# Local attention with one Abs_reciprocal_sqrt in place of Ln and Exp, and three steps of its pipeline moved by a quarter

## Chip, cores, metric

One core of one Trainium2 chip. The metric is the device time of one execution in microseconds; lower is better.

## What is computed

The program is a stack of four layers on x of shape (16, 256, 128), each `x = x + s * silu(g)` with s from a mixer and g from a second network. The change touches the second network of the first layer, a local-attention transformer of depth 2. Each of its two layers runs this attention (8 heads of 64, windows of 64 tokens; each row of 256 tokens is on its own here):

```python
h = shift_token(x)                       # second half of the channels comes from the token before
q, k, v = split(h @ wqkv)                # 8 heads of 64
q = l2norm(q) * qs;  k = l2norm(k) * ksc # t / max(||t||, 1e-12)
q, k = rotary_xpos(q, k)
sim = einsum(q * 8, k_of_own_and_previous_window), masked to 0 <= i - j <= 64
o = softmax(sim) @ v
x = x + o @ wo
```

A layer norm and a gated feed-forward with gelu follow. All data is float32.

## The kernel before

Data lies as 128 channels x 4096 tokens (16 rows of 256 tokens). The program is a sequence of stages, each a block in which the engines run their own instruction lists against each other with semaphores. `local_attention` (line 628) is such a stage and runs twice.

It is a pipeline over the 16 rows, written by `rows_pipeline` (line 598). Step i of an engine's list works on several rows at once: row i in lag 0, row i-1 in lag 1, and so on to row i-5. Steps 0 to 5 are written out, steps 6 to 14 are a hardware loop of three turns of three steps, steps 15 to 20 are written out. Each step has four quarters, x = 0 to 3. `live(i, lag)` says whether a row stands in that lag. Names with `la_` are this stage's tiles; s.la_... are its semaphores.

What happens to a row r, by lag:

- Lag 0 (step r). TensorE: `product(x)`, one per quarter (L711), queries of both token halves in x=0,1 and keys in x=2,3, into PSUM bank 0. ScalarE: the square of it (L883). VectorE: `rotate` (L962 to L964) and the sum of squares (L968). GpSimd: the sum tc of the two rotated parts (L694). The input of the product, hs, is the row with its lower 64 channels shifted by a token; `shift_in` on GpSimd (L674, L676) copies it one step ahead.
- Lag 1. At x=0 `inverse_norms` on VectorE: clamp of the sums of squares (L947); ScalarE makes y1 = vc^-0.5 of the 128x32 values (L867 and L869); VectorE refines it with three small operations (L949 to L951). Then GpSimd scales tc by it (L687), TensorE transposes (`columns_of`, L720, bank 1), ScalarE copies to QK (L878).
- Lag 2. TensorE: `project_values` (L785), two products of hs with wv, into bank 2; ScalarE copies them to V (L888). `scores` (L733) with masks, and VectorE's row maxima (L927, L928).
- Lag 3 and 4. Scores again with the keys on the partitions, minus the maxima (`keyed`, `keyed_masks`), ScalarE's Exp of them (L863), TensorE's `values` (L776 to L778) into bank 3, VectorE's `divide` (L916, L919).
- Lag 4. `turn` transposes the divided output in two halves into bank 2 (L797); ScalarE copies to oT (L893).
- Lag 5. `output` (L805, bank 1) at x=0, and VectorE adds the residual (L976).

Order within quarter x=0 of a step, as the lists have it: TensorE runs scores, keyed, their masks, columns_of, product(0), project_values, values, output. ScalarE runs the Exp, then Ln and Exp of the inverse norms, the QK copy, the square, the V copy. VectorE runs inverse_norms, divide, maximum, the negated maxima, rotate. An engine executes its list in order, so what stands behind a wait waits too. `values` of a quarter waits for the divide of the quarter before in its list (`la_divided`), as both use bank 3.

hs, QK and V have NS = 3 slots. shift_in(i+1) writes the slot from which project_values of row i-2 reads, hence its wait for `la_vprod`. Bank 2 is shared by project_values and turn; la_vread and la_turned count its readers.

The same program uses ScalarE's Abs_reciprocal_sqrt in `layer_norm` (L273) and `rms_norm` (L361), and Exp in three other attention stages (L1245). ScalarE's function tables are loaded by instructions that the compiler places (ACT_TABLE_LOAD in the trace); the preload at L851 names a set by hand.

Of the kernel before, what the change touches and what calls it, by code (L numbers as in the profile page):

```python
# [13 lines left out]
ACT = mybir.ActivationFunctionType  # L14
# [5 lines left out]
P = 128  # L20
# [8 lines left out]
H8, D64 = 8, 64  # L29
# [149 lines left out]
def at_least(eng, sem, value):  # L179

    if isinstance(value, int) and value <= 0:
        return
    eng.wait_ge(sem, value)
# [414 lines left out]
def rows_pipeline(eng, step, tail, slots):  # L598


    first = 6
    last = first + (B - 1 - first) // slots * slots
    for i in range(first):
        step(i, i % slots)
    with eng.Fori(first // slots, last // slots) as turn:
        for n in range(slots):
            step(turn * slots + n, n)
    for i in range(last, B + tail):
        step(i, i % slots)


def done(i, lag):

    return min(max(i - lag + 1, 0), B) if isinstance(i, int) else i - lag + 1


def live(i, lag):

    return not isinstance(i, int) or 0 <= i - lag < B
# [8 lines left out]
def local_attention(k, layer, w, rope, X0, Yd):  # L628

    nc, s, ps = k.nc, k.s, k.ps  # L630
    row0 = layer * B
    W65 = D64 + 1
    NS = 3
    HP8 = LA_PAIRS
    with ExitStack() as ctx:
        sb = lambda n, shape, dt=F32: ctx.enter_context(nc.sbuf_tensor(f"la{layer}_{n}", shape, dt))
# [3 lines left out]
        V = sb("v", [P, NS, 2, H8, W65])  # L640
# [4 lines left out]
        qn = sb("qn", [P, 2, TILE])  # L645
        ss = sb("ss", [P, 4, H8])
        vc = sb("vc", [P, 4, H8])
        lv = sb("lv", [P, 4, H8])
        y1 = sb("y1", [P, 4, H8])
        y2 = sb("y2", [P, 4, H8])  # L650
        rn = sb("rn", [P, 4, H8])
# [10 lines left out]
        heads = lambda v: v.rearrange("p (h d) -> p h d", d=D64)  # L662

        @block.gpsimd
        def _(pool):
            nc.gpsimd.memset(V[:, :, :, :, D64:W65], 1.0).then_inc(s.la_init, 1)
            nc.gpsimd.memset(m2[:], 0.0).then_inc(s.la_init, 1)
            nc.gpsimd.memset(pr[:], 0.0).then_inc(s.la_init, 1)
            pool.wait_ge(s.la_init, 4 * layer + 3)
            nc.gpsimd.memset(hs[64:128, :, 0:1], 0.0).then_inc(s.la_init, 1)  # L670
            pool.wait_ge(s.la_init, 4 * (layer + 1))

            def shift_in(r, n):
                nc.gpsimd.tensor_copy(hs[0:64, n, :], X0[0:64, bass.ds(r * L, L)]).then_inc(s.la_shifted, 1)  # L674
                pool.wait_ge(s.la_shifted, 2 * (row0 + r) + 1)
                nc.gpsimd.tensor_copy(hs[64:128, n, 1:L], X0[64:128, bass.ds(r * L, L - 1)]).then_inc(s.la_shifted, 1)  # L676
                pool.wait_ge(s.la_shifted, 2 * (row0 + r + 1))
            shift_in(0, 0)

            def step(i, n):  # L680
                for x in range(4):
                    if live(i, 1):
                        u = 4 * (row0 + i - 1) + x
                        if x == 0:
                            pool.wait_ge(s.la_norm, 3 * (row0 + i))
                        at_least(pool, s.la_qkt, u - 1)
                        nc.gpsimd.tensor_tensor(heads(qn[:, x % 2, :]), heads(tc[:, x, :]),  # L687
                                                rn[:, x, :].unsqueeze(2).to_broadcast([P, H8, D64]), ALU.mult
                                                ).then_inc(s.la_qn, 1)
                        pool.wait_ge(s.la_qn, u + 1)  # L690
                    if live(i, 0):
                        u = 4 * (row0 + i) + x
                        pool.wait_ge(s.la_rot, u + 1)
                        nc.gpsimd.tensor_tensor(tc[:, x, :], ta[:, x % 2, :], tb[:, x % 2, :], ALU.add).then_inc(s.la_tc, 1)  # L694
                        pool.wait_ge(s.la_tc, u + 1)
                    if live(i, -1) and x == 2:
                        if live(i, 2):
                            pool.wait_ge(s.la_vprod, 2 * (row0 + i - 1))
                        shift_in(i + 1, (n + 1) % NS)
            rows_pipeline(pool, step, 5, NS)  # L700

        @block.tensor
        def _(pe):
# [75 lines left out]
                m.then_inc(s.la_attended, 1)  # L779

            def project_values(i, n, t):
                at_least(pe, s.la_turned, 2 * (row0 + done(i - 1, 4)))
                at_least(pe, s.la_vread, 2 * (row0 + i - 2) + t)
                pe.nop(nofuse=True)
                nc.tensor.matmul(ps[:, 2, :], hs[:, n, t * P:(t + 1) * P], w("wv"), start=True, stop=True  # L785
                                 ).then_inc(s.la_vprod, 1)

            def turn(i, half):
                b = row0 + i - 4
                pe.wait_ge(s.la_divided, 4 * b + 2 * (half + 1))  # L790
                at_least(pe, s.la_vread, 2 * (row0 + done(i, 2)))
                at_least(pe, s.la_turned, 2 * b + half)
                pe.nop(nofuse=True)
                for c in range(2):
                    for q in range(2):
                        at = c * L + q * P
                        m = nc.tensor.transpose(ps[:, 2, at:at + P], ot[:, q, 2 * half + c, :], k.cf("identf"))  # L797
                m.then_inc(s.la_turn, 1)
# [18 lines left out]
            def step(i, n):  # L817
                for x in range(4):
                    row2, row3 = 2 + (x < 1), 3 + (x < 2)
                    if live(i, row2):  # L820
                        scores(i - row2, (n - row2) % NS, (x - 1) % 4)
                    if live(i, row3):
                        keyed(i - row3, (n - row3) % NS, (x - 2) % 4)
                        keyed_masks()
                    if live(i, row2):
                        score_masks()
                    row1 = 1 + (x < 1)
                    if live(i, row1):
                        if x == 1:
                            at_least(pe, s.la_stored, row0 + done(i, 5))  # L830
                        if x == 2:
                            at_least(pe, s.la_mt, row0 + done(i, 3))
                        columns_of(i - row1, (x - 1) % 4)
                    if live(i, 0):
                        product(i, n, x)
                    if live(i, 2) and x in (0, 1):
                        project_values(i, (n - 2) % NS, x)
                    if live(i, 4) and x in (2, 3):
                        turn(i, x - 2)
                    row = 3 + (x < 3)  # L840
                    if live(i, row):
                        values(i - row, (n - row) % NS, (x - 3) % 4)
                    if live(i, 5) and x == 0:
                        output(i)
                    if live(i, 3) and x == 1:
                        shifts(i)
# [1 line left out]

        @block.scalar
        def _(act):  # L850
            nc.scalar.preload_act_table_set("natural_log_exp_and_others")  # L851
            act.wait_ge(s.la_init, 4 * (layer + 1))

            def step(i, n):
                b = row0 + i
                for x in range(4):
# [7 lines left out]
                                             ).then_inc(s.la_prob, 1)  # L864
                    if live(i, 1) and x == 0:
                        act.wait_ge(s.la_clamped, b)
                        nc.scalar.activation(lv[:], vc[:], ACT.Ln).then_inc(s.la_ln, 1)  # L867
                        act.wait_ge(s.la_ln, b)
                        nc.scalar.activation(y1[:], lv[:], ACT.Exp, scale=-0.5).then_inc(s.la_rsqrt, 1)  # L869
                    row1 = 1 + (x < 1)  # L870
                    if live(i, row1):
                        p = (x - 1) % 4
# [4 lines left out]
                        t = p % 2  # L877
                        nc.scalar.copy(QK[:, nr, p // 2, :, t * P:(t + 1) * P], ps[:, 1, :].rearrange("p (c t) -> p c t", t=P)  # L878
                                       ).then_inc(s.la_qk, 1)
                    if live(i, 0):  # L880
                        act.wait_ge(s.la_product, 4 * b + x + 1)
                        at_least(act, s.la_ss, 4 * b + x - 1)
                        nc.scalar.activation(sq[:, x % 2, :], ps[:, 0, :], ACT.Square).then_inc(s.la_squared, 1)  # L883
                    if live(i, 2) and x in (0, 1):
                        act.wait_ge(s.la_vprod, 2 * (b - 2) + x + 1)
                        if live(i, 2 + NS):
                            at_least(act, s.la_attended, HP8 * (b - 1 - NS))
                        nc.scalar.copy(V[:, (n - 2) % NS, x, :, 0:D64], heads(ps[:, 2, :])).then_inc(s.la_vread, 1)  # L888
                    if live(i, 4) and x in (2, 3):
                        c = 2 * (x - 2)  # L890
                        act.wait_ge(s.la_turn, 2 * (b - 4) + x - 1)
                        at_least(act, s.la_out, b - 4)
                        nc.scalar.copy(oT[:, c:c + 2, :].rearrange("p c t -> p (c t)"), ps[:, 2, :]).then_inc(s.la_turned, 1)  # L893
                    if live(i, 3) and x == 1:
# [1052 lines left out]
class Signals:  # L1947


    def __init__(self, new):  # L1950
# [63 lines left out]
        self.la_rot = new("la_rot")  # L2014
        self.la_tc = new("la_tc")
        self.la_clamped = new("la_clamped")
        self.la_ln = new("la_ln")
        self.la_rsqrt = new("la_rsqrt")
        self.la_norm = new("la_norm")
        self.la_qn = new("la_qn")  # L2020
# [317 lines left out]
```

## Time and profile before

| | |
|---|---|
| median of 3 runs | 2861.19 us (2857.78 to 2866.0) |
| the profiled execution | 2866.0 us |
| its span | 2864.2 us |
| granted TensorE clock, mean | 0.892 |
| busy share of the span: PE, PEld, DVE, ACT, POOL | 80%, 51%, 54%, 38%, 22% |
| local attention, first run | about 218 to 635 us |
| local attention, second run | about 737 to 1156 us |

PE is TensorE's matmuls, PEld its weight loads, DVE VectorE, ACT ScalarE, POOL GpSimd. Busy shares are averages over stages with different limits. In the rows of the timeline the columns are start (us from the span's start), duration (us), engine, line, operation, output and input tile, shape, how many were merged; in brackets the idle time of the engine before it and what ended that. Matmuls overlap, so the distance of two starts tells more than a duration. The granted clock is given as a share of 2.4 GHz.

### The profile page before, as it was taken

The numbers are of one execution on the slowest core, as the hardware profiler recorded it, in microseconds if no ns is written. First come the engines' busy times: TensorE is split into PE (matmuls) and PEld (weight loads), VectorE is DVE, ScalarE is ACT, GpSimd is POOL, SyncE is SP. The second block draws the span as 40 slices with busy tenths as digits, with TensorE's granted clock in tenths as the row PEclk, the third lists the DMA queues.
The fourth block names the chain that finished last, engine by engine and source line by source line (L and its number), as shares of the span: only waits on it lengthen the run. The fifth ranks groups of instructions, "written<-read, shape, count | busy, mean of one in ns | idle before, by whom it ended". The sixth has DMA issues, their size and how long they took to land. (4 is left out here: it accounts for less than half of the span.)

```text
span 2864.2 us, 54204 instructions
## 1 busy us (share of the span) xinstructions
PE 2288.3 (80%) x18107; PEld 1471.6 (51%) x18108; DVE 1534.7 (54%) x5386; ACT 1077.9 (38%) x1788; POOL 636.7 (22%) x689
## 2 busy tenths in 40 slices
PE   4486999997799999774887548258886867999997
PEld 1133777773277778332444236224553314777774
DVE  4546666635566664445776213157774164665563
ACT  5533444433244443333555312124554340333233
POOL 0205444400344441011100220421110022221110
PEclk8798999999899999786999879669999865998898
DMA  2000000000000000002222310212220003333330
GB/s 111 0 0 1 1 1 0 1 1 0 0 1 1 0 0 1 0 4 63 80 72 63 145 53 21 63 33 74 71 75 19 34 0 110 94 112 90 93 95 31
DMA packets 81242, 115.84 MB, mean 40 GB/s; under 512 B 10352, under 2 KB 67184, under 8 KB 77720
## 3 DMA queue, kind: packets, MB, share of 16 engines
q1 hardware_dynamic: 79024, 109.48, 12.5%
q0 software_dynamic: 2048, 4.20, 0.5%
q8 instruction: 93, 1.52, 0.2%
q14 instruction: 77, 0.63, 0.1%
HBM read 69.70 MB, written 42.86 MB: 39 GB/s over the span
## 5 line engine op out<-in xcount | busy, mean ns | idle before, releaser
L1245 ACT ACTIVATE at_pr<-ps 128x768 f32<-128x768 f32 x384 | 311.7, 812 | 503.0 <-PE ps L1181 502.9
L1287 DVE CUSTOM_DVE_ANT_0 at_junk<-ps,conf 128x128 f32<-128x128 f32 x768 | 220.1, 287 | 237.7 <-PE ps L1163 218.4
L1289 DVE CUSTOM_DVE_ANT_0 at_junk<-ps,conf 128x256 f32<-128x256 f32 x768 | 321.5, 419 | 0.0
L1163 PE MATMUL ps<-at_ks,at_qs 40*128 40x128 f32 (+5 forms) x2048 | 224.0, 322 | 71.9 <-DMA at_ks<-scratch_alibi 27.3
L1175 PE MATMUL ps<-at_qs,at_ks 41*128 41x256 f32 (+5 forms) x2048 | 198.1, 292 | 60.6 <-ACT at_pr L1245 29.8
L694 POOL TENSOR_TENSOR la_tc<-la_ta,la_tb 128x512 f32<-128x512 f32 x128 | 162.1, 1266 | 309.5 <-DVE la_tb L964 309.2
L863 ACT ACTIVATE la_pr<-ps 128x640 f32<-128x640 f32 x128 | 90.1, 704 | 345.2 <-PE ps L763 345.2
L1175 PEld LDWEIGHTS ps<-at_qs,at_ks 41*128 41x128 f32 (+2 forms) x2048 | 141.2, 145 | 107.2 <-ACT at_pr L1245 55.4
L1163 PEld LDWEIGHTS ps<-at_ks,at_qs 40*128 40x128 f32 (+2 forms) x2048 | 105.8, 152 | 161.9 <-DVE at_m L1289 56.8
L1196 PE MATMUL ps<-at_pr,at_v 128*32 128x256 f32 (+1 forms) x3072 | 171.9, 335 | 16.3 <-issue 15.4
L711 PE MATMUL ps<-w_l0f,la_hs 128*128 128x512 f32 x256 | 145.2, 651 | 28.3 <-DVE la_tb L964 19.6
L1181 PE MATMUL ps<-cast 128*128 128x128 bf16 x1536 | 154.9, 224 | 0.0
L687 POOL TENSOR_TENSOR la_qn<-la_tc,la_rn 128x512 f32<-128x512 f32 x128 | 133.4, 1042 | 86.6 <-DVE la_rn L951 44.4
L1537 POOL TENSOR_TENSOR at_parts<-at_ta,at_tb 128x512 f32<-128x512 f32 x64 | 81.3, 1270 | 319.1 <-DVE at_tb L1527 319.1
L962 DVE TENSOR_TENSOR la_ta<-ps,la_tab 128x512 f32<-128x512 f32 x128 | 88.5, 692 | 116.9 <-ACT la_sq L883 116.9
L1196 PEld LDWEIGHTS ps<-at_pr,at_v 128*32 128x32 f32 x3072 | 91.8, 110 | 88.9 <-issue 51.9
L1181 PEld LDWEIGHTS ps<-cast 128*128 128x128 bf16 x1536 | 88.1, 98 | 57.3 <-issue 42.7
L733 PE MATMUL ps<-la_qk 64*128 64x128 f32 (+1 forms) x1024 | 104.9, 323 | 3.7 <-DVE la_nm L928 3.0
L927 DVE TENSOR_REDUCE la_nm<-ps 128x2 f32<-128x256 f32 x128 | 54.2, 424 | 90.8 <-PE ps L740 90.7
L776 PEld LDWEIGHTS ps<-la_v,la_pr 128*128 128x128 f32 x512 | 79.9, 191 | 43.2 <-issue 35.5
L883 ACT ACTIVATE la_sq<-ps 128x512 f32<-128x512 f32 x128 | 76.4, 597 | 62.0 <-PE ps L711 60.6
L776 PE MATMUL ps<-la_v,la_pr 128*128 128x65 f32 x512 | 94.8, 267 | 6.0 <-DVE la_ot L919 2.9
(308 smaller groups left out, 4930.3 us busy)
## 6 DMA issues: line engine op xcount, KB each, us to landing
scratch_latent<-at_parts SPq DMA_DIRECT2D x32, 640.0 KB, 4.8
at_qs<-scratch_latent SPq DMA_DIRECT2D x32, 320.0 KB
at_ks<-scratch_latent SPq DMA_DIRECT2D x32, 320.0 KB
scratch_alibi<-at_parts SPq DMA_DIRECT2D x32, 192.0 KB, 2.3
at_ks<-scratch_alibi SPq DMA_DIRECT2D x192, 32.0 KB
scratch_rope<-at_parts SPq DMA_DIRECT2D x32, 192.0 KB, 2.3
at_ks<-scratch_rope SPq DMA_DIRECT2D x192, 32.0 KB
moe_weights<-in_moe SPq DMA_DIRECT2D x1, 4096.0 KB, 20.7
```

Of the source, the lines that this page charges most:

```text
L687: nc.gpsimd.tensor_tensor(heads(qn[:, x % 2, :]), heads(tc[:, x, :]), rn[:, x, :].unsqueeze(2).to_broadcast([P, H8, D64]), ALU.mult).then_ ...
L694: nc.gpsimd.tensor_tensor(tc[:, x, :], ta[:, x % 2, :], tb[:, x % 2, :], ALU.add).then_inc(s.la_tc, 1)
L711: nc.tensor.matmul(ps[:, 0, :], hs[:, n, t * P:(t + 1) * P], w("wq" if p < 2 else "wk"), start=True, stop=True).then_inc(s.la_product, 1)
L733: nc.tensor.matmul(ps[:, 4 + e, cols:cols + hi - lo], q[:, first:first + P], kk[:, lo:hi], start=(cols == 0), stop=False, skip_group_check ...
L776: nc.tensor.matmul(ps[:, 3, o0:o0 + W65], p[:, P:2 * P], V[:, n, 0, h, :], start=True, stop=True)
L1163: m = nc.tensor.matmul(o[:, cols:cols + keys], q[:, block_q:block_q + P], kk[:, 0:keys], start=True, stop=True)
L1175: nc.tensor.matmul(ps[:, 6 + e, cols:cols + L - first], kk[:, keys:keys + P], q[:, first:L], start=(cols == 0), stop=False, skip_group_che ...
L1181: m = nc.tensor.matmul(ps[:, 6 + e, cols:cols + P], k.cb("ident"), k.cb("causal_k"), start=False, stop=(cols > 0), skip_group_check=True)
L1196: m = nc.tensor.matmul(o, V[:, n, q, 4 * half + j, 24 * slot:24 * slot + 32], pr[:, x % RING, e, cols:cols + L - first], start=(q == 0 and ...
L1245: nc.scalar.activation(pr[:, p % RING, :, :], ps[:, 6:8, 0:384], ACT.Exp, scale=scale).then_inc(s.at_prob, 1)
L1287: nc.vector.tensor_tensor_reduce(junk[:, x % 2, e, 0:P], ps[:, m + e, 0:P], k.cf("late")[:, P:2 * P], 1.0, BIG, ALU.add, ALU.max, m2[:, r, ...
L1289: last_max = nc.vector.tensor_tensor_reduce(junk[:, x % 2, e, P:3 * P], ps[:, m + e, P:3 * P], k.cf("late"), 1.0, BIG, ALU.add, ALU.max, m ...
```

## The change

In `local_attention`: the inverse norm's y1 comes from one activation with Abs_reciprocal_sqrt of vc, where Ln and Exp with scale -0.5 stood; the tile lv, the semaphore la_ln and the preload of a table set go. `shift_in` moves from quarter 2 to quarter 3 of its step. `project_values` runs in quarters 0 and 2 where it ran in 0 and 1, and `turn` in 1 and 3 where it ran in 2 and 3, with the waits that order them in bank 2.

```diff
-        lv = sb("lv", [P, 4, H8])
...
-                    if live(i, -1) and x == 2:
+                    if live(i, -1) and x == 3:
                         if live(i, 2):
                             pool.wait_ge(s.la_vprod, 2 * (row0 + i - 1))
                         shift_in(i + 1, (n + 1) % NS)
...
             def project_values(i, n, t):
-                at_least(pe, s.la_turned, 2 * (row0 + done(i - 1, 4)))
-                at_least(pe, s.la_vread, 2 * (row0 + i - 2) + t)
+                at_least(pe, s.la_turned, 2 * (row0 + done(i - 1, 4)) + (1 if t and live(i, 4) else 0))
...
             def turn(i, half):
                 b = row0 + i - 4
                 pe.wait_ge(s.la_divided, 4 * b + 2 * (half + 1))
-                at_least(pe, s.la_vread, 2 * (row0 + done(i, 2)))
+                at_least(pe, s.la_vread, 2 * (row0 + done(i - 1, 2)) + (half + 1 if live(i, 2) else 0))
...
-                    if live(i, 2) and x in (0, 1):
-                        project_values(i, (n - 2) % NS, x)
-                    if live(i, 4) and x in (2, 3):
-                        turn(i, x - 2)
+                    if live(i, 2) and x in (0, 2):
+                        project_values(i, (n - 2) % NS, x // 2)
+                    if live(i, 4) and x in (1, 3):
+                        turn(i, x // 2)
...
-            nc.scalar.preload_act_table_set("natural_log_exp_and_others")
             act.wait_ge(s.la_init, 4 * (layer + 1))
...
                     if live(i, 1) and x == 0:
                         act.wait_ge(s.la_clamped, b)
-                        nc.scalar.activation(lv[:], vc[:], ACT.Ln).then_inc(s.la_ln, 1)
-                        act.wait_ge(s.la_ln, b)
-                        nc.scalar.activation(y1[:], lv[:], ACT.Exp, scale=-0.5).then_inc(s.la_rsqrt, 1)
+                        nc.scalar.activation(y1[:], vc[:], ACT.Abs_reciprocal_sqrt).then_inc(s.la_rsqrt, 1)
...
-                    if live(i, 2) and x in (0, 1):
-                        act.wait_ge(s.la_vprod, 2 * (b - 2) + x + 1)
+                    if live(i, 2) and x in (0, 2):
+                        act.wait_ge(s.la_vprod, 2 * (b - 2) + x // 2 + 1)
...
-                    if live(i, 4) and x in (2, 3):
-                        c = 2 * (x - 2)
-                        act.wait_ge(s.la_turn, 2 * (b - 4) + x - 1)
+                    if live(i, 4) and x in (1, 3):
+                        c = x - 1
+                        act.wait_ge(s.la_turn, 2 * (b - 4) + x // 2 + 1)
...
-        self.la_ln = new("la_ln")
```

## Rows read from the trace of the kernel before

**Rows 1.** Windows: PE, PEld, DVE, ACT, POOL busy (instructions), clock, DMA share, GB/s.

```profile
220.00:240.00 20.00, 10.03 (x10) 2.30 (x10) 9.19 (x20) 3.37 (x7) 6.49 (x8) 0.53 0.00 0
...
331.60:355.30 23.70, 23.57 (x208) 18.60 (x207) 15.38 (x40) 10.21 (x20) 10.02 (x10) 1.00 0.01 2
```

**Rows 2.** Timeline of step 9, quarter x=0, by engine, and the next step's start.

```profile
402.30 0.70 ACT L863 ACTIVATE la_pr<-ps 128x640 f32<-128x640 f32 x1 [2.55 <-PE ps L763]
402.90 0.22 ACT L867 ACTIVATE la_lv<-la_vc 128x32 f32<-128x32 f32 x1
403.15 0.23 ACT L869 ACTIVATE la_y<-la_lv 128x32 f32<-128x32 f32 x1
...
404.65 0.58 ACT L888 COPY la_v<-ps 128x512 f32<-128x512 f32 x1 [0.18 <-PE ps L785]
410.03 0.70 ACT L863 ACTIVATE la_pr<-ps 128x640 f32<-128x640 f32 x1 [4.80 <-PE ps L763]
...
403.41 0.19 DVE L949 TENSOR_TENSOR la_y<-la_y 128x32 f32<-128x32 f32 x1 [1.37 <-ACT la_y L869]
...
404.29 0.42 DVE L919 TENSOR_TENSOR la_ot<-ps,la_rec 128x256 f32<-128x256 f32 x1
...
402.73 1.02 PE L711 MATMUL ps<-w_l0f,la_hs 128*128 128x512 f32 x2
403.59 1.02 PE L785 MATMUL ps<-w_l0f,la_hs 128*128 128x512 f32 x2
...
404.76 0.30 PEld L776 LDWEIGHTS ps<-la_v,la_pr 128*128 128x128 f32 x2 [0.98 <-DVE la_ot L919]
```

**Rows 3.** Timeline of ScalarE: table loads in layer_norm and in another attention.

```profile
642.53 1.28 ACT L273 ACT_TABLE_LOAD   x1
643.82 0.69 ACT L273 ACTIVATE ln_rs<-ps,eps 128x512 f32<-128x512 f32 x1
...
1344.22 1.28 ACT L1245 ACT_TABLE_LOAD   x1
1346.42 0.81 ACT L1245 ACTIVATE at_pr<-ps 128x768 f32<-128x768 f32 x1 [0.92 <-PE ps L1181]
```

**Rows 4.** Timeline of GpSimd in quarters 2 and 3 of step 9, and TensorE's next product.

```profile
420.94 0.39 POOL L674 COPY la_hs<-xn 64x256 f32 x1 [0.26 <-POOL la_tc L694]
421.49 0.40 POOL L676 COPY la_hs<-xn 64x255 f32 x1 [0.16 <-POOL la_hs L674]
...
424.53 1.27 POOL L694 TENSOR_TENSOR la_tc<-la_ta,la_tb 128x512 f32<-128x512 f32 x1 [1.52 <-DVE la_tb L964]
...
426.52 1.02 PE L711 MATMUL ps<-w_l0f,la_hs 128*128 128x512 f32 x2
```

**Rows 5.** Timeline of the filling steps: ScalarE's first square, product starts, one sum.

```profile
222.72 0.60 ACT L883 ACTIVATE la_sq<-ps 128x512 f32<-128x512 f32 x1 [3.51 <-PE ps L711]
...
233.16 2.07 PE L711 MATMUL ps<-w_l0f,la_hs 128*128 128x512 f32 x2 [2.07 <-DVE la_tb L964]
237.40 2.05 PE L711 MATMUL ps<-w_l0f,la_hs 128*128 128x512 f32 x2 [2.17 <-DVE la_tb L964]
...
242.11 1.92 PE L711 MATMUL ps<-w_l0f,la_hs 128*128 128x512 f32 x2
...
253.68 1.10 PE L711 MATMUL ps<-w_l0f,la_hs 128*128 128x512 f32 x2 [0.20 <-DVE la_tb L964]
...
257.96 1.07 PE L711 MATMUL ps<-w_l0f,la_hs 128*128 128x512 f32 x2
...
261.30 1.02 PE L711 MATMUL ps<-w_l0f,la_hs 128*128 128x512 f32 x2
...
268.40 1.02 PE L711 MATMUL ps<-w_l0f,la_hs 128*128 128x512 f32 x2
...
273.18 1.12 PE L711 MATMUL ps<-w_l0f,la_hs 128*128 128x512 f32 x2 [0.22 <-DVE la_tb L964]
...
267.87 1.27 POOL L694 TENSOR_TENSOR la_tc<-la_ta,la_tb 128x512 f32<-128x512 f32 x1
```

More of the change, by code:

```diff
@@ L883, in step @@
                         nc.scalar.activation(sq[:, x % 2, :], ps[:, 0, :], ACT.Square).then_inc(s.la_squared, 1)
-                    if live(i, 2) and x in (0, 1):
-                        act.wait_ge(s.la_vprod, 2 * (b - 2) + x + 1)
+                    if live(i, 2) and x in (0, 2):
+                        act.wait_ge(s.la_vprod, 2 * (b - 2) + x // 2 + 1)
                         if live(i, 2 + NS):
                             at_least(act, s.la_attended, HP8 * (b - 1 - NS))
-                        nc.scalar.copy(V[:, (n - 2) % NS, x, :, 0:D64], heads(ps[:, 2, :])).then_inc(s.la_vread, 1)
-                    if live(i, 4) and x in (2, 3):
-                        c = 2 * (x - 2)
-                        act.wait_ge(s.la_turn, 2 * (b - 4) + x - 1)
+                        nc.scalar.copy(V[:, (n - 2) % NS, x // 2, :, 0:D64], heads(ps[:, 2, :])).then_inc(s.la_vread, 1)
+                    if live(i, 4) and x in (1, 3):
+                        c = x - 1
+                        act.wait_ge(s.la_turn, 2 * (b - 4) + x // 2 + 1)
                         at_least(act, s.la_out, b - 4)
```

## The prediction

> **What bounds the kernel now.** The edits lie in local_attention, which runs twice; the rest keeps its instructions. I read the page first: span 2864.2 us in a run of 2866.0, TensorE busy 80%, ScalarE 38%. These are averages over a dozen stages, so next I read busy time by stretch [rows 1]. In the full part of the pipeline (331.6 to 355.3 us, one step) TensorE is busy for 23.57 of 23.70 us at clock 1.00, ScalarE for 10.21. Here TensorE sets the pace, and what delays TensorE counts in full. In the filling part (220 to 240 us) it is busy for 10.03 of 20 us at clock 0.53, so mostly at the lower level, 1.2 GHz; there a chain through all engines sets the pace.
>
> Then the timeline of one step, engine by engine [rows 2]. A step lasts from one query product of quarter x=0 to the next: 402.73 to 426.52, 23.8 us. The reader should see one chain in quarter x=0. ScalarE ends the Exp of the probabilities at 402.30 + 0.70 = 403.00. Ln and the second Exp follow, done at 403.15 + 0.23 = 403.38. VectorE, which has waited 1.37 us, starts at 403.41 on the inverse norms; reciprocal and divide stand behind them in its program, and the divide ends at 404.29 + 0.42 = 404.71. TensorE's weight load for the values product (L776) has waited 0.98 us for that and starts at 404.76. Its matmul before is the second half of L785: the pair starts at 403.59 and takes 0.86 (the distance from 402.73 to 403.59 for a like pair), so ends at 404.45. TensorE loses 0.3 us. So the inverse norm's result on ScalarE is on the path already: each us that it comes later is a us on the step, and coming earlier can bring at most 0.3.
>
> **The change, part by part.**
>
> *Ln and Exp become one Abs_reciprocal_sqrt.* The Ln (0.22 us) goes. The new function's duration on this tile isn't in the trace: the 128x32 row has 0.23 [rows 2], the 128x512 one of the same function 0.69 [rows 3]; the tile is the small one, I take 0.23. Without more this would be 0.25 us earlier per step. But Exp and Abs_reciprocal_sqrt don't seem to share a table set: behind a stage with the set of Ln and Exp, layer_norm loads a table before its Abs_reciprocal_sqrt, and behind norms the attention stages load one for Exp [rows 3]. The two functions alternate within each step, so I expect two loads per step wherever both run, at 1.28 us each. The load stands ahead of the wait for data: it ran at 1344.22, and the Exp that needs it then still waited 0.92 us, until 1346.42.
>
> The load for Exp: ScalarE's last work of x=0 is the copy at 404.65, and its next Exp had an idle of 4.80 us before it [rows 2]. 1.28 us fit. Cost nothing; without that cover it would be 1.28 per step. The load for the reciprocal root can start only behind the Exp of x=0: the next activation starts 1.29 behind the load's start (643.82 against 642.53), so the result comes at 403.00 + 1.29 + 0.23 = 404.52 instead of 403.38: 1.14 later. No cover. The divide, the values product and all of TensorE behind it are 1.14 late. Queued behind the load on ScalarE are the copy of the transposed keys, the square and the V copy; their readers (the output product, the rotation, the products of x=1) stand behind the values product or the divide in their engines' programs and move with them.
>
> Steps: Exp at x=0 runs from step 4, the reciprocal root in steps 1 to 16, both in 4 to 16: 13 steps. The load of step 1 comes right behind the last square of step 0, ahead of a wait for the clamp that VectorE computes after its last rotation, and none is needed again before the first Exp in step 3 at x=2. 13 x 1.14 = 14.8 us per layer. The Trainium skill, page "ScalarE: Activation LUTs", section "What ACT_TABLE_LOAD costs", puts a switch at about 2.66 us, load and drain. The trace does not agree: from load to next activation the row has 1.29 us [rows 3]. By the page's figure a step would be 2.51 later and the sum 36 us higher.
>
> *The removed preload.* Behind it ScalarE idled 3.51 us until its first square at 222.72 [rows 5]: nothing gained.
>
> *shift_in moves from x=2 to x=3.* It is two copies on GpSimd with a wait after each, 420.94 to 421.49 + 0.40, and 0.26 us between the sum before and the first: 1.21 us [rows 4]. In x=3 they stand behind the sum tc, which waits for VectorE's rotation: 424.53 + 1.27 = 425.80, plus 1.21 = 427.01. The query product of the next step, which needs both, starts at 426.52 now. It becomes about 0.5 us late, and with it the V projection behind it, which then ends at 404.45 + 0.5 = 404.95 on the scale of [rows 2]. The values product waits for the divide until 404.71 + 1.14 = 405.85. So this lateness lies within the other: nothing in the 13 steps. If the table loads weren't there it would cost: values at 405.0 instead of 404.76, about 0.25 per step.
>
> While the pipeline fills, nothing covers it. Now product(0) of steps 1 and 2 starts with the sum tc, at 237.40 and 253.68 [rows 5]; it would start after it: 1.27 + 1.21 + 0.05 = 2.5 us later. Part comes back, since the inverse norms run during the wait and no longer hold the rotation of x=0. From product to product an unhindered quarter takes 4.24 us at the half clock (233.16 to 237.40) and 3.34 at the full one (257.96 to 261.30); from product(0) to product(1) are 4.71 us in step 1, 4.28 in step 2, 4.78 in step 3. So 0.47, 0.94 and 1.44 come back: +2.0 in step 1, +1.6 in step 2. In step 3 the sum at 267.87 ends at 269.14, the copies 1.21 later at 270.35, product 2.0 late; and since shift_in no longer stands in front of the scaling in x=2, the sum itself comes some 0.25 sooner: +1.75, less 1.44, is 0.3. Together 3.9 us per layer, an estimate from these rows.
>
> *V projection from x=0,1 to x=0,2, turn from x=2,3 to x=1,3.* The same instructions change place in a TensorE that is full in each of these quarters. The divide that turn needs in x=1 is VectorE's first or second work of that quarter and turn TensorE's fourth. At most the 0.13 us per step that TensorE isn't busy could come of it; at worst TensorE waits for a copy of ScalarE (0.58, row 404.65), 15 us in all. The fullness of TensorE is nearer; I take 0.
>
> **Sum.** 2 x (14.8 + 3.9) = 37.4. From the profiled execution's 2866.0: 2903.4. That run is 4.8 above the median of 2861.2, so against the median 2898.6, rounded 2899.
>
> **Rivals.**
> - *The waits add up.* If the late product holds the values too, or TensorE stays at the half clock for some quarters more while filling (0.53 in [rows 1]; there a product pair takes 2.05 instead of 1.02), then 2 x 13 x 0.5 = 13 or 2 x 4 x 1.0 = 8 come on top, or a wait for a copy, 15: 2907 to 2920.
> - *The load costs more than its row*: between full instructions it holds ScalarE for as long again, 1.29 us more on each of 26 steps, 34: 2933. The rows speak against it (643.82 against 642.53), but they have one load per stage, none in a loop. The Exp's load would still fit in 4.80. By the figure of the Trainium skill's page named above it would be 1.37 more per step: an estimate of 2935.
> - *No loads*: the set that Exp gets here holds Abs_reciprocal_sqrt. No row excludes it strictly. Then 0.25 less from ScalarE, but the late product takes its place: 2 x (13 x 0.25 + 3.9) = 14: 2875, still slower.
> - *Not slower.* One mechanism: ScalarE's result at x=0 comes earlier instead of later, the gap before L776 closes, 0.25 per step. It decides if the new load doesn't stand between Exp and reciprocal root, and the first product isn't later than that 0.25. Then 2861 - 6.5 = 2855, and with the filling steps' 7.8 about 2863. That the change does not do what it says would look the same. Even at the best the gap of 0.3 us x 26 = 8 us bounds any gain.
>
> **Chances.** Forecast (2890 to 2906) 0.70; adding up 0.14; drain 0.04; no loads 0.06; not slower 0.06. Range 2875 to 2918: it leaves out the drain, the tail of adding up and most of not slower. A difference under 0.3% (8.6 us) can't be told from none. Slower 0.94; same 0.05; faster 0.01.
>
> **What would show it.** 56 table loads more in local attention (28 per layer), less two at the preload; a load of 1.28 us between the Exp and the reciprocal root of x=0; VectorE waiting about 2.5 us instead of 1.37 before L949; steps of 24.9 us instead of 23.7; ahead of the Exp of x=1 a load within idle time; product(0) of steps 1 and 2 waiting for GpSimd's second copy. I am wrong if no load stands there, if the step is under 24.5, or if it is over 25.3 because the product's lateness adds to the load.

## The result

| | before | changed |
|---|---|---|
| median | 2862.40 us (2857.78 to 2866.0, 4 runs) | 2909.49 us (2901.69 to 2917.51, 4 runs) |
| the profiled execution | 2866.0 us | 2911.34 us |
| its span | 2864.2 us | 2909.5 us |
| granted clock, mean | 0.892 | 0.885 |

The changed kernel is slower by 1.7%: ratio 1.0172, 95% interval 1.0141 to 1.0204, 47 us between the medians. The forecast was 2899 with a range of 2875 to 2918.

The profile after. First the page's line of busy times: ScalarE has 60.7 us more than before, TensorE's instructions are the same in number.

```profile
PE 2305.2 (79%) x18107; PEld 1476.4 (51%) x18108; DVE 1535.6 (53%) x5386; ACT 1138.6 (39%) x1810; POOL 637.8 (22%) x689
```

The windows by part of the pipeline, first of the kernel before, then of the changed one (columns as in [rows 1]). The first two lines of each are the filling steps 0 to 3 of the two layers, the next two run from the first product of step 4 to that of step 15, and the last two on to the end of the stage.

```profile
220.85:286.08 65.23, 47.29 (x247) 24.27 (x247) 42.55 (x94) 21.27 (x41) 35.90 (x36) 0.79 0.00 1
739.57:804.71 65.14, 47.44 (x246) 24.32 (x247) 42.56 (x94) 21.27 (x41) 35.87 (x36) 0.79 0.00 1
286.08:545.05 258.97, 257.55 (x2261) 204.25 (x2260) 168.54 (x439) 112.41 (x210) 110.25 (x110) 1.00 0.00 1
804.71:1063.71 259.00, 257.52 (x2260) 204.20 (x2259) 168.43 (x439) 112.43 (x210) 110.24 (x110) 1.00 0.00 1
545.05:634.93 89.88, 85.81 (x794) 71.91 (x792) 37.34 (x107) 30.50 (x55) 13.40 (x12) 1.00 0.01 1
1063.71:1155.84 92.13, 88.07 (x794) 73.31 (x792) 37.33 (x107) 30.51 (x55) 13.40 (x12) 0.97 0.01 1
```

```profile
219.09:292.29 73.20, 52.27 (x247) 25.83 (x247) 43.21 (x94) 24.31 (x41) 35.95 (x36) 0.70 0.00 1
763.56:835.00 71.44, 49.07 (x247) 24.85 (x247) 43.22 (x94) 24.29 (x41) 35.93 (x36) 0.77 0.00 1
292.29:563.75 271.46, 260.41 (x2259) 204.49 (x2259) 168.45 (x439) 136.62 (x221) 110.45 (x110) 1.00 0.00 1
835.00:1106.56 271.56, 260.41 (x2259) 204.53 (x2259) 168.35 (x439) 136.69 (x221) 110.47 (x110) 1.00 0.00 1
563.75:657.80 94.05, 87.77 (x792) 73.09 (x792) 37.33 (x107) 34.59 (x56) 13.43 (x12) 0.97 0.00 1
1106.56:1200.67 94.11, 87.85 (x792) 73.19 (x792) 37.32 (x107) 34.56 (x56) 13.43 (x12) 0.97 0.01 1
```

All of the difference lies here: 8.0 + 6.3 us in the filling, 12.5 + 12.6 in the full part, 4.2 + 2.0 at the end, 45.5 in sum, and the spans differ by 45.3. That the two agree so well is partly chance: outside these stages both executions took 2034 us, but the profiled executions of the kernels below, which have the same instructions there, took 2026 to 2043. The full part has 11 steps between those two products, so a step costs 1.14 us more.

Where a step loses it shows in the timeline of step 8, quarter x=0, which answers to [rows 2] and [rows 4]: first ScalarE, then VectorE, GpSimd and TensorE.

```profile
389.37 1.28 ACT L864 ACT_TABLE_LOAD   x1
390.66 0.23 ACT L864 ACTIVATE la_y<-la_vc 128x32 f32<-128x32 f32 x1
...
393.94 1.28 ACT L860 ACT_TABLE_LOAD   x1 [1.56 <-PE ps L777]
397.50 0.71 ACT L860 ACTIVATE la_pr<-ps 128x640 f32<-128x640 f32 x1 [2.27 <-PE ps L762]
...
390.93 0.19 DVE L944 TENSOR_TENSOR la_y<-la_y 128x32 f32<-128x32 f32 x1 [2.45 <-ACT la_y L864]
...
391.77 0.42 DVE L914 TENSOR_TENSOR la_ot<-ps,la_rec 128x256 f32<-128x256 f32 x1
...
389.24 0.40 POOL L675 COPY la_hs<-xn 64x255 f32 x1 [0.17 <-POOL la_hs L673]
...
389.78 1.12 PE L710 MATMUL ps<-w_l0f,la_hs 128*128 128x512 f32 x2 [0.45 <-POOL la_hs L675]
390.73 1.02 PE L783 MATMUL ps<-w_l0f,la_hs 128*128 128x512 f32 x2
392.34 0.41 PE L775 MATMUL ps<-la_v,la_pr 128*128 128x65 f32 x2 [0.58 <-DVE la_ot L914]
```

A load stands between the Exp and the reciprocal root, and the root begins 1.29 us behind the load's start. VectorE waits 2.45 us where it waited 1.37 in [rows 2]. TensorE waits twice: 0.45 us for GpSimd's second copy ahead of the first product, then 0.58 for the divide. The second wait ends last. The first lies within what the second would have cost anyway: e1 and e9 below, which do not have the first wait, have 1.3 us ahead of the values products and steps of the same length wherever the clock stays up. The load for the next Exp lies in idle time: the Exp still waited 2.27 us behind it. It didn't start right behind the V copy, though, but after a wait of its own (for the values products).

The loads at L864 are those for the root: 28, or 14 in each layer (columns: duration min, median, max in ns, first and last start in us). There are as many for Exp. In all the trace has 88 loads against 34, so 54 more: 56 less the two of the preload.

```profile
L864 ACT ACT_TABLE_LOAD  x28: 1283/1283/1283, 234.4 to 1131.1; - x28
```

The filling steps, which answer to [rows 5]: the last product of step 0, then product starts of steps 1, 2 and 3, the last product of step 3 and the first of step 4.

```profile
231.68 2.07 PE L710 MATMUL ps<-w_l0f,la_hs 128*128 128x512 f32 x2 [2.07 <-DVE la_tb L959]
238.15 2.08 PE L710 MATMUL ps<-w_l0f,la_hs 128*128 128x512 f32 x2 [4.40 <-POOL la_hs L675]
242.30 2.07 PE L710 MATMUL ps<-w_l0f,la_hs 128*128 128x512 f32 x2 [1.22 <-DVE la_tb L959]
...
257.06 2.07 PE L710 MATMUL ps<-w_l0f,la_hs 128*128 128x512 f32 x2 [2.76 <-POOL la_hs L675]
261.86 1.02 PE L710 MATMUL ps<-w_l0f,la_hs 128*128 128x512 f32 x2
...
273.76 2.08 PE L710 MATMUL ps<-w_l0f,la_hs 128*128 128x512 f32 x2 [2.35 <-POOL la_hs L675]
278.74 1.02 PE L710 MATMUL ps<-w_l0f,la_hs 128*128 128x512 f32 x2
...
286.86 1.02 PE L710 MATMUL ps<-w_l0f,la_hs 128*128 128x512 f32 x2
292.29 1.12 PE L710 MATMUL ps<-w_l0f,la_hs 128*128 128x512 f32 x2 [0.59 <-POOL la_hs L675]
```

The last two of these in the kernel before:

```profile
281.40 1.02 PE L711 MATMUL ps<-w_l0f,la_hs 128*128 128x512 f32 x2
286.08 1.02 PE L711 MATMUL ps<-w_l0f,la_hs 128*128 128x512 f32 x2
```

Product(0) of each step, step 4 included, waits for GpSimd's copies. And it still runs at the lower level of the clock (a pair in 2.07 us) in steps 2 and 3, where the kernel before had 1.10 and 1.02.

### The profile page after: what moved, and what is told of

It reads as the page before. It is cut to its first block and busy times, and to the rows that moved or that the text cites. A ratio compares the mean times of both kernels' runs of the same rounds, so it can differ in the third digit from the quotient of the medians.

```text
span 2909.5 us, 54198 instructions
## 1 busy us (share of the span) xinstructions
PE 2305.2 (79%) x18107; PEld 1476.4 (51%) x18108; DVE 1535.6 (53%) x5386; ACT 1138.6 (39%) x1810; POOL 637.8 (22%) x689
## 5 line engine op out<-in xcount | busy, mean ns | idle before, releaser
L710 PE MATMUL ps<-w_l0f,la_hs 128*128 128x512 f32 x256 | 152.5, 680 | 54.4 <-POOL la_hs L675 36.3
```

Of the source, the lines that this page charges most:

```text
L710: nc.tensor.matmul(ps[:, 0, :], hs[:, n, t * P:(t + 1) * P], w("wq" if p < 2 else "wk"), start=True, stop=True).then_inc(s.la_product, 1)
```

## The experiments

Ten kernels. "Step" is the mean from the first product of step 4 to that of step 15, divided by 11, in both layers. Step 4 is shorter than the others, so the mean lies some 0.15 us under the typical step. "Filling" is steps 0 to 3 of each layer. Both are read from the profiled execution. Each ratio is to executions of the kernel before from the same series of runs, so ratios compare better across kernels than medians do.

| kernel | median us | ratio to before (95%) | filling us | step us |
|---|---|---|---|---|
| before | 2862 to 2868 | 1 | 65.2, 65.1 | 23.54 |
| changed | 2909.5 | 1.0172 (1.0141 to 1.0204) | 73.2, 71.4 | 24.68 |
| e1: root only | 2913.6 | 1.0169 (1.0142 to 1.0196) | 66.7, 65.9 | 25.16, 25.31 |
| e2: moves only | 2883.2 | 1.0065 (1.0039 to 1.0091) | 73.3, 71.5 | 23.81 |
| e3: shift_in only | 2886.5 | 1.0072 (1.0048 to 1.0096) | 73.2, 71.6 | 23.80 |
| e4: changed, shift_in early while filling | 2904.5 | 1.0137 (1.011 to 1.0164) | 67.3, 68.1 | 24.68 |
| e8: root and shift_in | 2910.9 | 1.0147 (1.0129 to 1.0166) | 73.2, 73.4 | 24.68 |
| e9: changed, shift_in early | 2912.2 | 1.0150 (1.0126 to 1.0174) | 63.8, 64.4 | 25.30, 25.31 |
| e5: changed, root ahead of Exp | 2885.3 | 1.0062 (1.0044 to 1.0079) | 73.3, 74.0 | 23.81 |
| e10: e1, root ahead of Exp | 2858.7 | 0.9961 (0.9944 to 0.9977) | 66.0, 65.9 | 23.17 |
| e6: before, Ln and Exp ahead of Exp | 2853.5 | 0.9952 (0.9934 to 0.997) | 64.6, 65.0 | 23.18 |
| e11: e6 with V projection and turn moved | 2856.7 | 0.9962 (0.9943 to 0.9981) | 67.0, 67.9 | 23.18 |

### e1: the reciprocal root alone

```diff
-            nc.scalar.preload_act_table_set("natural_log_exp_and_others")
...
-                        nc.scalar.activation(lv[:], vc[:], ACT.Ln).then_inc(s.la_ln, 1)
-                        act.wait_ge(s.la_ln, b)
-                        nc.scalar.activation(y1[:], lv[:], ACT.Exp, scale=-0.5).then_inc(s.la_rsqrt, 1)
+                        nc.scalar.activation(y1[:], vc[:], ACT.Abs_reciprocal_sqrt).then_inc(s.la_rsqrt, 1)
```

> Only the activation is changed: Abs_reciprocal_sqrt for Ln and Exp, preload out; shift_in, V projection and turn stay where they were. Theory (the load between Exp and root is exposed in 13 steps per layer at 1.14 us each): steps of 24.8 us, filling steps as before, 30 us more than before, ratio 1.010. Rival (loads hidden, the moves cost the time): ratio under 1.003.

Measured: 1.0169, some 47 us more, not 30. Most steps are 24.85 us as expected, but seven between step 4 and step 15 of the two layers are 26.5. The windows of step 7 and step 8 and of 3.6 us within step 7:

```profile
360.28:386.81 26.53, 25.24 (x208) 19.69 (x207) 15.34 (x40) 12.46 (x21) 10.04 (x10) 0.94 0.01 2
386.81:411.66 24.85, 23.55 (x209) 18.70 (x207) 15.33 (x40) 12.39 (x21) 10.04 (x10) 1.00 0.01 2
...
364.82:368.40 3.58, 3.58 (x12) 2.40 (x11) 1.67 (x4) 1.28 (x1) 2.31 (x2) 0.52 0.02 5
```

And TensorE's timeline in quarter x=0 of the same two steps:

```profile
363.46 0.41 PE L776 MATMUL ps<-la_v,la_pr 128*128 128x65 f32 x2 [1.29 <-DVE la_ot L916]
...
364.82 3.63 PE L805 MATMUL ps<-la_oT,w_l0f 128*128 128x256 f32 x8
...
389.99 0.41 PE L776 MATMUL ps<-la_v,la_pr 128*128 128x65 f32 x2 [1.30 <-DVE la_ot L916]
...
391.35 1.95 PE L805 MATMUL ps<-la_oT,w_l0f 128*128 128x256 f32 x8
```

TensorE stood idle for 1.3 us ahead of the values products in each of the two steps. In step 7 the granted clock then was at 0.52, the lower level nearly throughout, and the output product took 3.63 us instead of 1.95. So the load costs its own 1.16 us in each step, and in some steps 1.67 more through the clock: 2 x 11 x 1.16 + 7 x 1.67 = 37, and the two full parts are 37.3 us longer than before's. The fillings add 2.2 us and the ends of the two stages 9.4.

### e2 and e3: the moves alone, and shift_in alone

e2 is the changed kernel with Ln, Exp and preload put back. e3 is the kernel before with one line changed:

```diff
-                    if live(i, -1) and x == 2:
+                    if live(i, -1) and x == 3:
```

> The changed kernel with Ln, Exp and the preload put back: only the moves of shift_in, V projection and turn are left. Theory: steps of 23.9 to 24.2 us (the late product is no longer covered by a load, 0.25 to 0.5 per step), filling steps 14 us longer over both layers (as the changed kernel shows: 8.0 and 6.3), so 20 to 27 us more than before, ratio 1.007 to 1.009. Rival (the moves are free outside the filling): 14 us, 1.005. Rival (all of it comes from the loads): ratio under 1.003.

> The kernel before with shift_in alone moved to quarter 3. Theory: the same as with all the moves, 20 to 27 us more than before, since V projection and turn only change place in a full TensorE. Rival (the V projection's or turn's new place costs or gains): over 4 us apart from the kernel with all moves.

Measured: 1.0065 and 1.0072, steps of 23.81 and 23.80 and the same filling. So without the loads the moves cost 17 to 20 us, at or somewhat under the lower end of what was expected. All of it comes through shift_in; that V projection and turn stand elsewhere changes nothing. The wait of the late product is what a step loses (e3, step 9):

```profile
409.55 1.12 PE L711 MATMUL ps<-w_l0f,la_hs 128*128 128x512 f32 x2 [0.37 <-POOL la_hs L676]
```

A step is 0.26 us longer on the mean, where 0.25 was forecast for the case without loads.

### e4: shift_in early while the pipeline fills

```diff
-                    if live(i, -1) and x == 3:
+                    if live(i, -1) and x == (2 if isinstance(i, int) and i < 3 else 3):
```

> The changed kernel with shift_in in quarter 2 in steps 0 to 2 and in quarter 3 from step 3 on. Theory: the filling steps go back to 65 to 66 us per layer from 73.2 and 71.4, so 12 to 14 us less than the changed kernel and 32 to 34 more than before, ratio 1.012; steps 5 to 15 unchanged at 24.85. Rival (the filling is longer because of the clock or the lost preload, not because of shift_in): under 4 us less than the changed kernel.

Measured: 5.9 and 3.4 us less in the filling, 9.3 and not 12 to 14; the steps are unchanged. The median is 5.0 under the changed kernel's, with intervals that overlap. So shift_in makes the filling longer, but 5.0 us over the two fillings of the kernel before are left. Some 1.5 us of these are shift_in too, as it is late again in step 3: from the last product of step 3 to the first of step 4 are 5.42 us (282.39 to 287.81) where the kernel before has 4.68. The rest goes with the clock: TensorE has the lower level for 37.5 and 39.0 us of these fillings, for 27.3 of each of those before.

### e8 and e9: what keeps the clock up

e8 is e1 with shift_in in quarter 3. e9 is the changed kernel with shift_in in quarter 2.

> The loads and the late shift_in together, V projection and turn where they were before. With the loads alone TensorE stands idle once for 1.3 us in quarter 0 and its clock fell to the lower level for 3.4 us in 3 to 5 steps of each layer, each such step 1.67 us longer. Theory (the late query product splits that idle time in two and so the clock stays up): no step over 25.3 us, the time of the changed kernel within 4 us. Rival (it is the V projection's and turn's new places that keep the clock up): steps of 26.5 us as with the loads alone, and 12 us more than the changed kernel.

> The changed kernel with shift_in in quarter 2 of every step: loads, V projection and turn moved, shift_in early. Theory (the late product keeps the clock up): steps of 26.5 us appear again, filling of 66 to 68 us, about the time of the kernel with the loads alone. Rival (V projection and turn keep it up): all steps under 25.3 us, 12 us less than the changed kernel.

Measured: e8 has no step over 25.2 us (24.68 on the mean, exactly the changed kernel's); e9 has eight of 26.5 in that part again, e1 had seven. Two windows of e9, steps 7 and 8:

```profile
357.01:383.48 26.47, 25.18 (x208) 19.75 (x207) 15.34 (x40) 12.45 (x21) 10.04 (x10) 0.94 0.01 2
383.48:408.33 24.85, 23.55 (x208) 18.69 (x207) 15.33 (x40) 12.39 (x21) 10.05 (x10) 1.00 0.01 2
```

So it is the late query product that keeps the clock at its upper level in these steps. With it TensorE's idle time in x=0 is in two pieces and somewhat shorter (0.45 and 0.58 us), where it is 1.3 in one piece without it; whether the parting or the smaller sum does it, no run separates. The filling of e9, 63.8 and 64.4 us, came out below the 66 to 68 expected. The changed kernel, e1, e8 and e9 end within 5 us of each other. What shift_in costs while filling (changed against e1: 6.5 and 5.5 us) it gives back in the full part (5.3 and 6.9).

### e5, e10, e6: the same instructions in another order

In each, the inverse norm's activation is put ahead of the Exp of quarter 0 in ScalarE's list: e5 from the changed kernel, e10 from e1, e6 from the kernel before. The edit of e6 (e5 and e10 have the Abs_reciprocal_sqrt in its place):

```diff
                 for x in range(4):
+                    if live(i, 1) and x == 0:
+                        act.wait_ge(s.la_clamped, b)
+                        nc.scalar.activation(lv[:], vc[:], ACT.Ln).then_inc(s.la_ln, 1)
+                        act.wait_ge(s.la_ln, b)
+                        nc.scalar.activation(y1[:], lv[:], ACT.Exp, scale=-0.5).then_inc(s.la_rsqrt, 1)
                     row3 = 3 + (x < 2)
                     if live(i, row3):
...
-                    if live(i, 1) and x == 0:
...
```

> The changed kernel with the Abs_reciprocal_sqrt placed ahead of the Exp of quarter 0 on ScalarE. Theory (what costs is that the load stands between the Exp and a result that TensorE waits for): the load of the root now falls in ScalarE's idle time ahead of the clamp, the load for Exp delays the Exp of quarter 0 by 1.3 us, whose probabilities are needed a quarter later. Steps of 24.0 us as in the kernel with all moves and no loads, 20 us less than the changed kernel, with the same 56 loads. Rival (the number of loads costs, wherever they stand): no faster than the changed kernel.

> The kernel before with Ln and Exp of the inverse norms placed ahead of the Exp of quarter 0. Theory: their result comes 0.7 us earlier, the gap of 0.3 us in TensorE before the values product closes, steps of 23.4 us instead of 23.7, 6 to 8 us less than before, ratio 0.997 to 0.998. Rival (the Exp of the probabilities is on the path as well): no gain or a loss.

> The loads alone (Abs_reciprocal_sqrt, no moves), with the root placed ahead of the Exp of quarter 0. Theory (a load costs only where a result waits behind it): steps of 23.3 us, as with Ln and Exp placed first, no fall of the clock in the full part, filling 64 to 67 us; about 2854 us with 56 loads more, ratio 0.994 to 0.998. Rival (56 loads cost something wherever they stand, as in the Exp that is 1.3 us late): at least 8 us more than the kernel with Ln and Exp first.

Measured: e5 has e2's step, 23.81: as if there were no loads, though it has all of them. e6 is faster than before by 0.5%, and e10 by 0.4%, with 54 loads more than e6. Both intervals lie below 1. e6 gained 14.8 us where 6 to 8 were expected. Its steps explain the expected part: the two full parts are 8.1 us shorter, and the two stages in all 10.0 (820.4 us against 830.4 in the profiled executions). The rest of the 14.8 is not in these stages, and elsewhere the instructions are the same. ScalarE in e10, around quarter 0 of step 8:

```profile
374.20 1.28 ACT L858 ACT_TABLE_LOAD   x1
376.51 0.23 ACT L858 ACTIVATE la_y<-la_vc 128x32 f32<-128x32 f32 x1 [1.03 <-DVE la_vc L944]
376.76 1.28 ACT L865 ACT_TABLE_LOAD   x1
378.06 0.70 ACT L865 ACTIVATE la_pr<-ps 128x640 f32<-128x640 f32 x1
```

The first load lies in idle time (the root still waited 1.03 us for the clamp behind it), the second makes the Exp late, and nobody waits for that Exp in this quarter. The windows of e10 and e6 from step 4 to step 15, in this order:

```profile
285.64:540.48 254.84, 254.84 (x2260) 205.12 (x2259) 169.45 (x441) 137.62 (x222) 110.27 (x110) 1.00 0.00 1
```

```profile
283.84:538.75 254.91, 254.91 (x2261) 205.03 (x2259) 168.55 (x440) 113.13 (x212) 110.23 (x110) 1.00 0.00 1
```

TensorE is busy without a gap in both. 24.5 us more of work on ScalarE in this stretch cost nothing. Over both stages e10 takes 820.6 us and e6 820.4. So the 5.1 us between their medians do not come from these stages, and the intervals overlap. The Trainium skill, page "ScalarE: Activation LUTs", section "Table sets: the hidden batching unit", advises to batch activations by table set and not by function. The changed kernel agrees with it, at 1.14 us per step; e10 shows that unbatched loads cost nothing where they lie in idle time or ahead of a result that nobody waits for yet.

### e11: V projection and turn moved, everything else at its best

e11 is e6 with V projection and turn in their new quarters.

> Ln and Exp first, and V projection and turn in their new quarters, shift_in early: no loads, no late product. Theory (V projection and turn only change place): within 4 us of the kernel with Ln and Exp first and the old places, steps of 23.3 us. Rival (the spread V projection is worth something once the waits are gone): over 4 us faster.

Measured: steps of 23.18 as in e6, median 3.2 above e6's, intervals that overlap. The two moves are worth nothing that these runs can tell. Its fillings are 2.4 and 2.8 us longer, with the lower clock level for 37.5 and 39.3 us of them against 23.8 and 30.7 in e6.

## Why the prediction was right, and where it missed

- *Abs_reciprocal_sqrt needs a table of its own, two loads per step, 56 in all.* Right: 54 more, with the preload's two gone.
- *The load for the root is exposed with 1.14 us.* Right: 12.49 and 12.56 us over 11 steps are 1.14 each, and e1's undisturbed steps are 1.16 longer. The root's own 0.23 us, taken from the Exp of the same shape, was right to the hundredth.
- *The load for Exp is hidden.* Right in what it costs: behind it 2.27 us of idle time were left. That it starts at once and ahead of every wait was wrong. It stood behind a first wait. In the first step of each turn of the hardware loop it stood directly ahead of the Exp and made it 1.3 us later. Those steps took 25.0 to 25.2 us against 24.8 in the others, where the kernel before has 23.8 against 23.7.
- *The late product of shift_in is covered by the load in full steps and costs 0.25 without it.* Right: the step of e8 is that of the changed kernel, and e3 shows 0.26 where there is no load. What the prediction didn't see is that this wait has a use: with the load alone the clock falls in some steps (e1, e9). That the full parts came out as forecast, 25.1 us longer, is luck in this respect: with the loads alone they were 37.3 longer.
- *V projection and turn count as 0.* Right: e2 against e3, e8 against the changed kernel, e11 against e6.
- *3.9 us per layer while filling.* This is the step that missed: 8.0 and 6.3 were measured. The mechanism was right, each first product waits for the copies, but the size of both of its terms was off.
  - The term "2.5 us later" was too large. Ahead of step 1 the interval before the first product is 6.47 us against 4.24, so the copies cost 2.23; that step 0 is 2.51 longer is luck, as the other 0.28 is the clock at its start. Ahead of step 2 they cost 2.39 and 1.44 in the two layers, with the clock at its lower level in the first; 2.5 were forecast. Ahead of step 3 they cost 1.42 (5.42 against 4.00) where about 1.75 were forecast, and ahead of step 4 another 0.75 (5.43 against 4.68), which the sum left out.
  - The term "part comes back" was far too large. In step 1 it was right, 0.56 for 0.47 (4.15 against 4.71). In step 2 0.94 was to come back, but the first interval is 4.80 us against 4.29 before, and in step 3 1.44, but it is 4.98 against 4.78: nothing came back in either.
  - The first product and the V projection ran at the lower clock level there, in both layers. The prediction had this as the first rival, "TensorE stays at the half clock for some quarters more", with 8 us. Not all of the 6.5 us that came on top is the clock, though. The second filling of the changed kernel and the second of e10 have the lower level for nearly the same time, 32.3 and 32.4 us, and take 71.4 and 65.9. As an estimate from this pair, the late copies cost 5.5 us per layer where 3.9 were forecast, which is about half of the 6.5, and the clock is the other half. Against that, about 0.4 us per layer of this is lateness that the full part then has less in step 4.
- *13 steps of 1.14 per layer, two of them in the end part.* 2 x 2 x 1.14 = 4.6 were to come there, 6.2 did. The difference goes with the clock near the end, which differs between before's own layers too: 89.9 us at 1.00 and 92.1 at 0.97.

So 37.4 us were forecast and 45.3 measured between the two profiled executions; 6.5 of the 8 lie in the filling, the rest at the end. Of the rivals, "adding up" came in part: the clock and the waits while filling, but not the late product on top of the load in the full steps. "No loads", the doubled load and "not slower" did not.

The prediction bounded any gain by 0.3 us per step, with the table function in its old place. The order alone was worth 0.37 (23.68 to 23.31 in a typical step, e6), slightly over that bound.

Why just those steps of e1 and e9 have the fall, and not each with the same idle time, stays open.

## What to carry to other kernels

Before counting table loads, ask what stands behind each: a load costs what the nearest waiting result loses, 1.14 us per step here or nothing at all with the same loads in another order. Look for a small activation that a long chain waits for, standing behind a large one that nobody waits for yet, and swap them; here that beat both kernels, the one before by 0.4 to 0.5%. Where TensorE is nearly full, look at the granted clock right behind each stall, as the stall can cost more than its own length: here 1.16 us, and 1.67 more in some steps.

## What the hardware showed that was not expected

- With a stall of 1.3 us once per 24.85 us step TensorE's granted clock fell to the lower level for some 3.4 us in 7 of 22 steps (e1) and in 8 of 22 (e9), each 1.6 to 1.7 us longer. With two stalls of 0.45 and 0.58 us in the same quarter (changed kernel) it fell in none of 22, and in none of e8.
- Like fillings of one program run differently long: those of the changed kernel 73.2 and 71.4 us with the clock at 0.70 and 0.77, those of e4 67.3 and 68.1, of e9, which has shift_in early in the same steps 0 to 2, 63.8 and 64.4 with the lower level for 23.7 and 27.3 us. Only about 0.75 us of what parts e4 from e9 is the late shift_in of step 3. A difference of 2 to 3 us in the filling, or 0.1% in time, is therefore no sign of an edit.
